# Two linear attentions and two expert layers on 8 cores: state from moments of keys and normed tokens, first expert's share on ScalarE, end in halves, new order of all queues

### What does this kernel compute?

```python
    # tokens x (1, 1024, 256); 16 heads of 16; every matmul fp32
    x = x + attn_a(layernorm(x))     # ternary weights for qkv and proj; decayed attention, chunks of 128
    x = x + ffn(layernorm(x))
    x = x + attn_b(layernorm(x))
    x = x + ffn(layernorm(x))

# attention A, one chunk
def step(S, qkv_c):
    qi, ki, vi = qkv_c
    scores = jnp.einsum('bhtd,bhsd,hts->bhts', qi, ki, mask)
    intra = jnp.einsum('bhts,bhsd->bhtd', scores, vi)
    cross = jnp.einsum('bhtd,ht,bhde->bhte', qi, lam_t, S)
    o = scale * (intra + cross)
    kv = jnp.einsum('bhtd,ht,bhte->bhde', ki, lam_rev, vi)
    return (lam_T * S + kv, o)

# attention B, linear and causal, state over all earlier tokens
    q, k, v = (proj(wq), proj(wk), proj(wv))
    q = (q @ fq1_w.T + fq1_b) * (q @ fq2_w.T + fq2_b)
    k = (k @ fk1_w.T + fk1_b) * (k @ fk2_w.T + fk2_b)
    kv = jnp.einsum('bhncd,bhnce->bhnde', kc, vc)      # summed over the earlier chunks
    inter = jnp.einsum('bhncd,bhnde->bhnce', qc, kv)
    s = jnp.where(tril, jnp.einsum('bhncd,bhnmd->bhncm', qc, kc), 0.0)
    o = inter + jnp.einsum('bhncm,bhnmd->bhncd', s, vc)
    o = o * jax.lax.rsqrt(jnp.mean(o * o, axis=-1, keepdims=True) + EPS) * norm_w
    return o.transpose(0, 2, 1, 3).reshape(B, L, D) @ wo.T

# feed-forward, 8 experts, 2 of them weighted per token
    probs = softmax(x @ router_w + router_b); top 2, divided by their sum, as gates (0 for the other six)
    expert_out = gelu(jnp.einsum('bsh,ehd->ebsd', x, expert_w) + expert_b[:, None, None, :])
    combined = jnp.einsum('bse,ebsd->bsd', gates, expert_out)
    return jnp.einsum('bsd,df->bsf', combined, out_w) + out_b
```

### Which lines change?

The state of attention B is the sum over blocks of keys transposed times values, and values are normed tokens times the value weights. So for the blocks ahead of the core's own but the last, the new kernel accumulates the 256x256 product of normed tokens and keys (the moments) in all of GB, and multiplies it once by the value weights at the end (state_values); the projection of values stays for the core's own block and the last one. The normed tokens are kept in four buffers, and a block's validity is multiplied into the factor of its norm by a second GpSimd operation. The weighted sum's first product is made by ScalarE (first_share). In the last round squares, their sums, the factors of the head norm, the transposes behind them, the output projection, the last step of the weighted sum, and the transposes, splits and products behind it go by halves of 128 columns. The router's low pass of the last round stands two matmuls earlier. ScalarE loads the table of the last gelu ahead of the last x split. The decays' signs come with the constants, so VectorE's negations go; the value weights have a buffer of their own, so the eviction of keys of block 5 no longer waits for their split. The order of all four queues is new, of which the first and the last parts are shown for TensorE and ScalarE. Every queue calls the same functions as before otherwise.

```diff
         x2, x2_own, f1, f2, kk, q_own, k_own, v_b = (slots[:, i, :] for i in range(8))
-        bn = slots[:, 10:12, :]
+        bn = slots[:, 8:12, :]
+        kv_T = slots[:, 5:7, :]
...
             def root_b(u):
                 since(pool, k_var, u + 1)
                 since(pool, k_bn, u)
-                pool.tensor_tensor(rs_b[:], var_b[:], mhalf[:, 0:1], ALU.pow).then_inc(k_rs, 1)
+                n = ORDER[u]
+                pool.tensor_tensor(valid_rs[:], var_b[:], mhalf[:, 0:1], ALU.pow).then_inc(k_pow, 1)
+                pool.wait_ge(k_pow, u + 1)
+                pool.tensor_tensor(rs_b[:], valid_rs[:], c[:, C_VALID + n:C_VALID + n + 1], ALU.mult).then_inc(k_rs, 1)
...
+                pool.wait_ge(s_norm2, 2)
+                pool.tensor_scalar(wsq[:], wsq[:], EPS32, 1.0 / D, ALU.add, ALU.mult).then_inc(s_norm2, 1)
 
             def causal_decay():
...
+            def first_share(u):
+                since(act, f_gelu, GROUPS * u + 1)
+                since(act, f_gate, u + 1)
+                since(act, f_acc, (E - 1) * u)
+                if u == 0:
+                    act.wait_ge(s_mlo, 1)
+                act.activation(acc[:, 0, :], hb[:, 0, 0:D], ACT.Copy, scale=gates[:, 0:1]).then_inc(f_acc0, 1)
+
             def hi_a(u):
                 since(act, f_aT, u + 1)
                 since(act, f_y, u)
+                if u == LAST:
+                    for k in range(KH):
+                        act.wait_ge(f_aT, u + 1 + k)
+                        act.activation(a_hi[:, P * k:P * k + P], (TF, KB)[k][:, 0:P], ACT.Copy).then_inc(f_ahi, 1)
+                    return
                 act.activation(a_hi[:], TF[:, 0:D], ACT.Copy).then_inc(f_ahi, 1)
 
             def hi_b(u):
...
-                if u == OWN_U + 1:
-                    act.wait_ge(k_proj, OWN_U + 2)
+                    act.wait_ge(k_proj, pair_of(u))
...
 
             def copy_values(u):
-                since(act, b_v, u + 1)
-
...
+            def state_moments():
+                act.wait_ge(k_G, NT - 2)
+                act.wait_ge(b_turn, 1)
+                act.activation(kv_T, GB[:].rearrange("p (i d) -> p i d", i=KH), ACT.Copy).then_inc(b_m, 1)
...
             queries_own()
             hi_a(7)
             hi_b(6)
+            hi_b(7)
+            state_moments()
+            copy_values(7)
             root_table()
-            copy_values(6)
-            hi_b(7)
-            copy_values(7)
             squares_b()
             roots_b()
+            gelu_table()
             hi_x(8)
-            gelu_table()
             tanh(8)
             gelu(8, 0)
+            first_share(8)
             gelu(8, 1)
...
 
             def sums_own():
-                pe.wait_ge(b_sq, 1)
                 for f in range(KH):
+                    pe.wait_ge(b_sq, f + 1)
                     last = pe.matmul(GB[:, D + 8 * f:D + 8 * f + 8], sq_o[:, f, :], c[:, C_BLOCK:C_BLOCK + P:DH],
                                      start=True, stop=True)
                 last.then_inc(b_red, 1)
 
             def turn_r():
-                pe.wait_ge(b_newton, 3)
                 for f in range(KH):
-                    last = pe.transpose(GB[:, P * f:P * f + P], z2[:, P * f:P * f + P], ident)
-                last.then_inc(a_zT, 1)
+                    pe.wait_ge(b_newton, 3 + f)
+                    pe.transpose((GB, KB)[f][:, 0:P], z2[:, P * f:P * f + P], ident).then_inc(a_zT, 1)
 
             def project_out(u):
                 if u < LAST:
                     since(pe, a_zhi, u + 1)
                     since(pe, a_zlo, u + 1)
                 else:
-                    pe.wait_ge(a_z2, 1)
                     pe.wait_ge(s_wos, 1)
                 if u == 0:
                     pe.wait_ge(s_tern, 2)
                 passes = [(z_hi, wproj_t), (z_lo, wproj_t)] if u < LAST else [(z2, wo_f)]
                 for k in range(KH):
+                    if u == LAST:
+                        pe.wait_ge(a_z2, k + 1)
                     for i, (z, w) in enumerate(passes):
...
                 for i, (h, w) in enumerate(((x_hi, we_hi), (x_hi, we_lo), (x_lo, we_hi))):
-                    if i == 2 and g == 0:
+                    if i == (1 if u == LAST else 2) and g == 0:
                         since(pe, f_lo, u + 1)
...
             def turn_a(u):
-                since(pe, f_acc, E * u + E)
+                since(pe, f_acc, (E - 1) * (u + 1))
 
                 if u + 1 < NT:
                     pe.wait_ge(f_lgs, u + 2)
+                elif u + 1 == NT:
+                    pe.wait_ge(f_x, u)
+                if u == LAST:
+                    pe.transpose(TF[:, 0:P], acc[:, 1, 0:P], ident).then_inc(f_aT, 1)
+                    pe.wait_ge(f_acc, (E - 1) * (u + 1) + 1)
+                    pe.transpose(KB[:, 0:P], acc[:, 1, P:2 * P], ident).then_inc(f_aT, 1)
+                    return
                 for k in range(KH):
                     last = pe.transpose(TF[:, P * k:P * k + P], acc[:, 1, P * k:P * k + P], ident)
                 last.then_inc(f_aT, 1)
 
             def mix_out(u):
                 since(pe, f_ahi, u + 1)
+                if u == LAST:
+                    for k in range(KH):
+                        pe.wait_ge(f_ahi, u + 1 + k)
+                        for i, (h, w) in enumerate(((a_hi, wout_hi), (a_hi, wout_lo), (a_lo, wout_hi))):
+                            if i == 2:
+                                pe.wait_ge(f_alo, u + 1 + k)
+                            last = pe.matmul(mixed(u), h[:, P * k:P * k + P], w[:, k, :],
+                                             start=(k == 0 and i == 0), stop=(k == KH - 1 and i == 2))
+                    last.then_inc(f_y, 1)
+                    return
                 if u < NT - 1:
...
                     pe.wait_ge(k_f, pair_of(u))
                     pe.wait_ge(k_f1, pair_of(u))
-                else:
-                    pe.wait_ge(b_vcopy, u)
                 for k in range(KH):
-                    last = pe.transpose(KB[:, P * k:P * k + P], bn[:, u % 2, P * k:P * k + P], ident)
+                    last = pe.transpose(KB[:, P * k:P * k + P], bn[:, u % 4, P * k:P * k + P], ident)
                 last.then_inc(k_T, 1)
 
...
                     return
-                since(pe, b_vcopy, u + 1)
                 since(pe, k_prod, pair_of(u) + 1)
                 if u == 0:
                     pe.wait_ge(p_qT, NT)
                     pe.wait_ge(p_kT, NT)
+                if u == NT - 1:
+                    pe.wait_ge(b_vcopy, 2)
+                    for f in range(KH):
+                        last = pe.matmul(GB[:, P * f:P * f + P], kk[:, P * f:P * f + P], v_b[:, P * f:P * f + P],
+                                         start=False, stop=True, skip_group_check=True)
+                else:
+                    for i in range(KH):
+                        last = pe.matmul(GB[:, D * i:D * i + D], bn[:, u % 4, P * i:P * i + P], kk, start=(u == 0 and i == 0),
+                                         stop=(u == NT - 2), skip_group_check=True)
+                last.then_inc(k_G, 1)
+
+            def state_values():
+                pe.wait_ge(b_m, 1)
                 for f in range(KH):
-                    last = pe.matmul(GB[:, P * f:P * f + P], kk[:, P * f:P * f + P], v_b[:, P * f:P * f + P],
-                                     start=(u == 0 and f == 0), stop=(u == NT - 1), skip_group_check=True)
-                last.then_inc(k_G, 1)
+                    for i in range(KH):
+                        pe.matmul(GB[:, P * f:P * f + P], kv_T[:, i, P * f:P * f + P], wv_f[:, i, P * f:P * f + P],
+                                  start=(f == 0 and i == 0), stop=False, skip_group_check=True)
 
             def inter_b():
...
-            warm_up(3)
+            warm_up(2)
...
             turn_qk(1)
+            turn_qk(2)
             state_products(1)
-            turn_qk(2)
+            fold(1)
             state_products(2)
-            fold(0)
+            scores(0)
             project(3)
-            scores(0)
             turn_qk(3)
             state_products(3)
-            fold(1)
+            heads(0)
+            turn_h(4)
...
-            project_out(2)
-            experts(1, 0)
+            experts(1, 2)
+            turn_a(0)
             turn_h(7)
-            experts(1, 1)
-            experts(1, 2)
             turn_qk(6)
-            turn_a(0)
             experts(1, 3)
             mix_out(0)
             inter(3)
             scores(4)
             turn_x(2)
             project(7)
...
             own_queries()
             experts(7, 3)
             own_turns()
+            state_b(4)
             turn_a(7)
             turn_b(6)
-            state_b(4)
             mix_out(7)
             project_k(6)
             scores(8)
-            values_b(6)
             turn_b(7)
+            state_b(6)
             project_k(7)
-            state_b(6)
             values_b(7)
+            state_values()
+            state_b(7)
             heads_own()
```

(173 more changed lines are left out.)

592 lines of the change are left out of this document (279 added, 313 removed).

### Where does the old version spend its time?

One profiled execution on the slowest core, in us unless ns is written; L12 is line 12 of the kernel. 1 busy time (PEld: TensorE's weight loads), 2 busy tenths in 40 slices (PEclk: granted clock), 3 DMA queues, 4 the chain that ended last, 5 costly groups with the idle time before them and its releaser, 6 DMA issues. The chain is left out here.

```text
span 191.5 us, 4408 instructions; the slowest of 8 cores (186.9 to 191.5 us)
## 1 busy us (share of the span) xinstructions
PE 173.9 (91%) x1570; PEld 152.0 (79%) x1570; DVE 153.6 (80%) x435; ACT 83.9 (44%) x208; POOL 61.2 (32%) x85
## 2 busy tenths in 40 slices
PE   7959699788799999999999999999899988899793
PEld 7959599676587978979979988988788867777682
DVE  0847989898989998998998989989888896814482
ACT  2237959566665426436044224234234326120440
POOL 5000537869863441122610425114123131110200
PEclk9978879999999999999999999999999999999998
DMA  6999997000000000000000000000000000000000
GB/s 177 135 257 246 318 295 240 7 0 3 0 0 5 0 2 3 3 0 0 0 5 2 3 0 0 3 0 2 3 0 0 3 0 2 3 0 0 0 3 27
DMA packets 4117, 8.38 MB, mean 44 GB/s; under 512 B 512, under 2 KB 1920, under 8 KB 3840
## 3 DMA queue, kind: packets, MB, share of 16 engines
q1 hardware_dynamic: 4096, 8.10, 15.6%
HBM read 7.96 MB, written 0.13 MB: 42 GB/s over the span
## 5 line engine op out<-in xcount | busy, mean ns | idle before, releaser
L1638 DVE SCALAR_TENSOR_TENSOR wout_f<-hb,gates,wout_f 128x256 f32<-128x256 f32 x63 | 32.4, 514 | 3.3
L669 ACT ACTIVATE hb<-EX 128x512 f32<-128x512 f32 x35 | 20.4, 601 | 25.3 <-PE EX L1120 23.2
L1120 PE MATMUL EX<-we_hi,x_hi 128*128 128x512 f32 x70 | 23.6, 418 | 0.3 <-issue 0.3
L1120 PE MATMUL EX<-we_hi,x_lo 128*128 128x512 f32 x70 | 22.1, 397 | 0.0
L1120 PE MATMUL EX<-we_lo,x_hi 128*128 128x512 f32 x70 | 22.0, 395 | 0.0
L402 POOL TENSOR_TENSOR rs_f<-var_f,mhalf 128x1 f32<-128x1 f32 x9 | 5.6, 622 | 32.5 <-DVE var_f L1575 32.5
L1120 PEld LDWEIGHTS EX<-we_lo,x_hi 128*128 128x128 f32 x70 | 13.2, 188 | 3.2
L1120 PEld LDWEIGHTS EX<-we_hi,x_lo 128*128 128x128 f32 x70 | 13.0, 188 | 3.1 <-DVE x_lo L1587 0.2
L1120 PEld LDWEIGHTS EX<-we_hi,x_hi 128*128 128x128 f32 x70 | 11.5, 189 | 1.9 <-issue 0.7
L886 PE MATMUL S<-ones 128*128 128x128 f32 x74 | 12.1, 334 | 1.0 <-POOL mhalf L356 1.0
L886 PEld LDWEIGHTS S<-ones 128*128 128x128 f32 x74 | 11.6, 247 | 1.0 <-POOL mhalf L356 1.0
(11 more groups left out here) (251 smaller groups left out, 499.7 us busy)
## 6 DMA issues: line engine op xcount, KB each, us to landing
we_f<-in_wexp SPq DMA_DIRECT2D x2, 1024.0 KB, 13.3
wqkv_f<-in_wqkv SPq DMA_DIRECT2D x2, 384.0 KB, 4.1
rw<-in_rows SPq DMA_DIRECT2D x1, 644.0 KB, 15.8
xs<-in_x SPq DMA_DIRECT2D x1, 640.0 KB, 12.3
sbd<-in_wlast SPq DMA_DIRECT2D x2, 256.0 KB, 7.1
kT<-in_wlast SPq DMA_DIRECT2D x2, 256.0 KB, 8.2
c<-in_cst SPq DMA_DIRECT2D x1, 266.5 KB, 9.2
xs<-in_x SPq DMA_DIRECT2D x1, 256.0 KB, 9.5
```

The lines of the kernel that those rows point to most:

```text
L669: act.activation(hb[:, g, :], EX[:, g % 2, :], ACT.Gelu_apprx_tanh).then_inc(f_gelu, 1)
L1120: last = pe.matmul(EX[:, g % 2, :], h[:, P * k:P * k + P], w[:, k, group(g)], start=(k == 0 and i == 0), stop=(k == KH - 1 and i == 2))
L1638: dve.scalar_tensor_tensor(out=acc[:, e % 2, :], in0=h, scalar=gates[:, e:e + 1], in1=acc[:, (e + 1) % 2, :], op0=ALU.mult, op1=ALU.add).t ...
```

### How fast was the old version?

| what | us |
|---|---|
| time, median of 3 runs | 191.47 (190.75 to 192.03) |
| profiled execution, its own time | 193.32 |
| span of its slowest core (core 5) | 191.5 |
| spans of the 8 cores | 186.9 to 191.5 |
| PE busy (TensorE matmul) | 173.9 (91%) |
| PEld busy (TensorE weight load) | 152.0 (79%) |
| DVE busy (VectorE) | 153.6 (80%) |
| ACT busy (ScalarE) | 83.9 (44%) |
| POOL busy (GpSimd) | 61.2 (32%) |

### What happened to the run time?

Faster: a run takes 0.69% less time than it did.

The changed kernel takes 190.18 us (median of 20 runs, 188.79 to 191.01) against 191.57 us for the kernel before beside it: a ratio of 0.9931, 95% interval 0.9908 to 0.9954. It is faster by 1.4 us, about a third of the 3.9 us forecast.

What follows compares the result with a forecast made beforehand. The prediction took TensorE's own work to set the pace in the middle. Its terms, 1.2 + 1.8 + 1.2 + 0.2 = 4.4 us off, less 0.5 us for collisions, gave about 3.9 us: 187.6 us, range 184.6 to 190.4.

Steps and rivals of the forecast that it cites:

- TensorE's saved work: Before 160 us: six value projections dropped, wider state products added; some 1.2 us less, given back in part behind it.
- VectorE's relief: Mostly first 60 us and 140 to 160 us: eight products leave VectorE for ScalarE, which has room; counted as 1 us.
- 0.8 us for the order: New queue order, mostly in the first 60 us and at 140 to 160 us: 0.8 us off.
- collisions: New collisions, no place given: 0.5 us taken off the summed gain of 4.4 us.
- The sum over TensorE: Whole kernel: dropped projections against wider state products and the product with value weights; TensorE saves only about 0.5 us.
- At the picked state: Before the last keys: one projection less saves 0.7 us; root's second GpSimd step and moments take back 0.5 us; 0.2 us net.
- The halves of the end: End chain: output projection under scaling 0.6 us, last accumulation and what follows 0.4 us, squares and earlier router pass 0.2 us.
- the earlier router pass: In the end chain, together with squares: 0.2 us off.
- The rival in the prediction: Eight rounds: longer root and later first share make TensorE wait some 0.7 us each, 193.2 us; slower by over 1%: 0.06.
- no clear change: Whole kernel: time within 1% of the kernel before, chance 0.20.

### Why was the prediction wrong?

The direction was right and the time of 190.18 us lies in the stated range of 184.6 to 190.4 us, close to its upper end, but the gain was 1.4 us where 3.9 us were forecast. Below, "gates" is the instruction with which VectorE sums the gates of an expert layer, once in each of nine rounds; the "picked state" is the instruction with which it takes what it needs out of the finished state of attention B; "old order" is the order of the queues in the kernel before. Stretches are read on one core of each trace, without a clock fall behind the first gates.

**The main cause of the measured outcome** is that the work taken out of TensorE had been covering its waits for VectorE, so that most of it came back as waits. From the first to the eighth gates projections and state products take 1.9 us less of TensorE's time than before, and by the eighth gates the kernel is 0.5 us ahead (147.0 us for 147.5). From 60 to 150 us TensorE idles for 2.1 us, where it idled for 0.9 us:

```profile
60.00:150.00 90.00, 87.92 (x763) 75.12 (x762) 81.30 (x250) 35.93 (x93) 25.78 (x42) 1.00 0.01 1
```

How much comes back depends on the order. With all the new functions on the old order the kernel was 1.4% slower than before (ratio 1.0142, 1.0091 to 1.0192); in the new order it is 0.7% faster (0.9931, 0.9908 to 0.9954). So the new order is worth about 2.1% to these functions, and most of that only wins back what they lose without it. In the new order both large parts pay: with the first product of the weighted sum back on VectorE the ratio was 1.0008, 0.8% above the changed kernel, and with the values put back 1.0109, 1.8% above it. The last figure is an upper bound, as in the rounds 2.3 of the 3.5 us that this kernel loses are waits of the projections at the places where they were put in.

**TensorE's saved work was counted as time, whatever the order, and that was the wrong step.** The prediction read TensorE as the limit of the middle (19.96 of 20 us busy) and took 1.2 us of saved work there as 1.2 us of time, with 1 us more for VectorE's relief and 0.8 us for the order, each by itself. The work is indeed saved: from the first to the eighth gates the projections take 9.1 us for 13.2, and four state products 3.9 us for 1.7. But TensorE was full because pieces of its work covered steps of VectorE or ScalarE. With the state from moments alone on the old order, projections and state products took 2.3 us less there and everything else 3.4 us more; TensorE was busy for 86.7 of 90 us where it had been 89.1, and the stretch grew from 89.0 to 90.0 us. The whole kernel was 2.3% slower (1.0229, 1.0169 to 1.0289): 1.1% on a core without a clock fall, the rest with more falls to half clock (1.2 GHz) on the slowest cores. At one place the wait is seen directly: where the first value projection had stood between an output projection and a router pass, TensorE now waited 0.58 us for VectorE's x_lo, and the router pass came no sooner behind the output projection. By the eighth gates the prediction had 2.5 us (1.2 + 1.8 less 0.5 for collisions), and 0.5 us came. The new kernel's rounds alone look 1.8 us faster (87.2 us for 89.0), but its first gates come 1.3 us later (59.8 us for 58.5), because the new order does one block's scores more ahead of them, 1.1 us of TensorE's work and 1.2 us of VectorE's.

**The sum over TensorE was right within half a microsecond.** It said 0.5 us saved in all; to the picked state the trace has 4.7 us less projections, 3.4 us more state products and 1.2 us for the product of moments and value weights, 0.1 us saved. One wide product takes 0.98 us (0.9 forecast), the end product 1.19 us (0.9 forecast). A wide product is two fp32 matmuls of 256 columns, about 0.49 us each, against 0.12 us for one fp32r pass of 256 columns. The Trainium skill, "FP8 and Floating Point Precision", section TensorE Precision Notes, says that true fp32 takes four passes through the array. The trace agrees: four times 0.12 us.

**VectorE's relief is time only if nothing of it comes back as a wait.** The forecast took 1 us for it, saying that ScalarE had room. ScalarE did, but the product is in a chain. With this move alone on the old order VectorE waited 0.68 us from its gates to its second step, for ScalarE's 0.51 us product and two handovers, where with its own product of 0.36 us the same took 0.55 us; the kernel was 0.6% slower (1.0063, 1.0030 to 1.0095). In the new order the same move takes 1.9 us off the rounds (87.2 us for 89.1) and is worth 0.8%. So this term was too small for the new order and had the wrong sign for the old one.

**At the picked state** 0.4 us came (17.5 us from the eighth gates, 17.9 before) where 0.2 us were forecast.

**The halves of the end gave less than half of their 1.2 us.** From the picked state to the last sum pass 19.4 us before and 19.2 us after. Three things make this up. (1) The product of the probabilities with the values of the own block moved behind the last state product, so the state product starts earlier, and the first use of the state waits for the other: with the moments alone this stretch grew by 0.4 us. (2) The first product on ScalarE costs 0.1 us in the last round (with that move alone 7.2 us for 7.1 from the last gates to the last sum). (3) What is left for the halves, the earlier router pass and the table is a gain of 0.4 to 0.7 us: 0.7 us when (1) and (2) are added to the 0.2 us, 0.4 us when the kernel with the values put back, 19.1 us here, is taken against 19.4 us and (2). The parts are seen in the trace. In the last round of the kernel before the head norm's factor was one VectorE step:

```profile
172.77 0.42 DVE L1752 SCALAR_TENSOR_TENSOR wqkv_f<-r 128x256 f32<-128x256 f32 x1
...
174.20 0.73 PEld L1062 LDWEIGHTS TT<-wo_f,wqkv_f 128*128 128x128 f32 x4 [0.26 <-DVE wqkv_f L1759]
...
175.47 0.42 DVE L1563 TENSOR_TENSOR wqkv_f<-TT,we_f 128x256 f32<-128x256 f32 x1 [1.32 <-PE TT L1062]
...
188.87 0.42 DVE L1651 TENSOR_TENSOR wq_n<-TT,wproj_f 128x256 f32<-128x256 f32 x1 [0.66 <-PE TT L1141]
```

From that step to the residual sum is 2.70 us (172.77 to 175.47); in halves it is 2.45 us (170.18 to 172.63): 0.25 us gained where 0.6 us was forecast. Two halves take VectorE 0.49 us and not 0.42, and when TensorE starts the output projection, at 171.40 us, the second half needs only 0.05 us more, so the projection of the first half covers almost nothing. The last weighted step took 0.50 us whole and 0.62 us in two halves; from its start to the final sum's start pass 2.41 us in halves (183.38 to 185.79) and 2.52 us before (186.35 to 188.87), 0.1 us gained where 0.4 us was forecast. The Trainium skill, "VectorE: DVE Perf Modes", section The TRN2 errata — SBUF-src ops pay a fixed extra latency per instruction, says that VectorE and ScalarE pay a fixed cost per instruction on operands from SBUF, so that one large tile pays it once and many small ones pay it each. The trace agrees: the two halves together take 0.12 us more than the whole step. And the router's low pass, two matmuls earlier, brought the gates 0.46 us sooner (6.78 us from the last residual to the gates before, 6.32 us after), but the steps behind them then waited for the experts' gelus, whose start TensorE sets: from the same residual to the last step pass 10.88 us before and 10.75 us after.

**The rival in the prediction was that the longer root and the later first product make TensorE wait some 0.7 us in each of eight rounds, for 193.2 us.** With all parts on the old order the time was 194.8 us, so a loss of that size was no idle thought, but that the numbers are near is luck. VectorE waited for the root for 0.6 us in all with the moments alone, in two places, and the later product cost 0.6 us over all the rounds; what was lost beside that is the missing cover and clock falls. The chance given to no clear change, 0.20, was too low for a change whose sum of removed work was half a microsecond.

**The clock does not explain the small gain.** All eight cores of the changed kernel fell to half clock for 3.4 or 6.8 us between 28 and 42 us, after 10 us in which TensorE was busy for only 6.9 us (7.1 us on one core), and three cores of the kernel before had no fall there. But with the order of the front put back two cores had no fall, and their first gates came at 59.8 and 60.0 us, where the changed kernel's earliest came at 59.8 us with a fall; the time was 189.98 us against 190.18 us. By the ratios, 0.9887 (0.9849 to 0.9925) against 0.9931, a few tenths of a per cent may still lie in the front.

What stays open: how much of the loss of the moments on the old order comes from the second GpSimd step in the root beyond the 0.6 us that VectorE waited for it, as it was not run apart; whether waits of TensorE bring the clock falls that went with the losses; and how much of the 3.5 us that the values cost in the new order is due to their places, 2.3 us of it being waits there.

### What carries over to other kernels?

A queue that reads 99% busy after tuning is not a resource of which each microsecond saved is won: here its pieces covered latencies of the other engines. Before a piece of work is taken out, find what it covers, by the next instruction behind it and when the input of that one is ready; if that is later than the piece's start, expect the difference as a wait and plan the new order with the change. And a step cut in halves gains what overlaps less a second fixed cost: on VectorE here the two halves of a 0.50 us step took 0.62 us together, so cut only where the overlap gained is longer than those 0.12 us. When two orders are compared by stretches between marks, first see which work stands on which side of a mark.

### What did the runs show that was not expected?

A state product as small as two fp32 matmuls costs more than a whole value projection of six fp32r passes: 0.98 us against 0.79 us. The first product on ScalarE takes 0.51 us from SBUF, where VectorE's took 0.36 us. And the stretch of 89 us over the rounds repeats within 0.1 us on all eight cores of the kernel before, while the executions' times spread over 2 to 4 us, so single traces tell changes apart that medians of three times don't.
